# Loading the first data in order of need, placing B12 without reuse, and finishing the last visit product by product

**Profile.** The page is one execution under the profiler, slowest core; times in us unless marked ns, Lnnn a source line. Parts: engine busy times, 40 slices in busy tenths (PEclk is TensorE's granted clock), DMA queues, the critical chain, the costliest instruction groups (busy, mean ns, idle before and its releaser), DMA issues.

```text
span 930.7 us, 14409 instructions
## 1 busy us (share of the span) xinstructions
PE 903.7 (97%) x3988; PEld 741.4 (80%) x3988; DVE 758.1 (81%) x1134; ACT 652.5 (70%) x890; POOL 201.9 (22%) x284
## 2 busy tenths in 40 slices
PE   6999999999999999999999999999999999999994
PEld 5778888888888888887778888888888888888883
DVE  6666788887979797898766798898988988889875
ACT  4777666666667666676777786777867778677774
POOL 3112213131222222131113113122131221312102
PEclk7999999999999999999999999999999999999997
DMA  9997979999797979799988997989989899898932
GB/s 150 146 126 100 106 83 119 88 118 106 100 105 101 105 101 106 99 139 123 181 108 98 128 156 90 139 117 125 151 99 136 118 123 151 101 135 120 120 93 102
DMA packets 100283, 109.67 MB, mean 118 GB/s; under 512 B 6944, under 2 KB 97312, under 8 KB 99104
## 3 DMA queue, kind: packets, MB, share of 16 engines
q0 software_dynamic: 71648, 74.47, 82.6%
q1 hardware_dynamic: 28336, 34.61, 12.0%
q10 hardware_dynamic: 272, 0.26, 0.1%
HBM read 293.86 MB, written 16.78 MB: 334 GB/s over the span
## 4 chain that ended last, share of the span: by engine, by line
PE 91%; ACT 4%; DMA 3%; issue 1%; DVE 0%; SPq 0%; POOLq 0%; POOL 0%; ACTq 0%
PE acc L389 76%; PE acc L357 9%; PE acc L334 3%; PE acc L336 3%; DMA x_raw<-x 2%; ACT s_ring L485 1%; ACT t_parts L457 1%; DMA edges<-c_first 1%; ACT s_ring L470 0%; ACT t_parts L462 0%; ACT last_std L533 0%; ACT b L447 0%; ACT edges L525 0%; SPq L259 0%; ACT p_copies L493 0%
## 5 line engine op out<-in xcount | busy, mean ns | idle before, releaser
L389 PE MATMUL acc<-s_ring,t_parts 128*128 128x512 f32 x3136 | 735.9, 394 | 0.0
L389 PEld LDWEIGHTS acc<-s_ring,t_parts 128*128 128x128 f32 x3136 | 588.0, 188 | 124.0 <-DVE s_ring L671 0.8
L671 DVE TENSOR_TENSOR s_ring<-edges 128x1536 fp32r<-128x1536 uint8 x224 | 393.3, 1756 | 104.2 <-PE acc L389 89.8
L478 ACT ACTIVATE s_ring<-edges 128x1024 fp32r<-128x1024 uint8 x224 | 237.2, 1059 | 161.4 <-PE acc L389 91.0
L213 POOL DMA_DIRECT2D edges<-adj x256 | 184.3, 728 | 634.2 <-DVE deg_bytes L680 356.8
L470 ACT ACTIVATE s_ring<-edges 128x1024 fp32r<-128x1024 uint8 x256 | 267.9, 1046 | 4.1 <-PE acc L389 2.5
L357 PE MATMUL acc<-s_ring,t_parts 128*128 128x512 f32 x384 | 104.6, 403 | 9.9 <-ACT s_ring L485 7.7
L680 DVE TENSOR_TENSOR deg_bytes<-deg_bytes,edges 128x512 uint16 (+1 forms) x256 | 107.4, 420 | 1.7
L357 PEld LDWEIGHTS acc<-s_ring,t_parts 128*128 128x128 f32 x384 | 73.1, 193 | 30.8 <-ACT s_ring L485 13.5
L665 DVE TENSOR_TENSOR edges<-edges 128x1024 uint16<-128x1024 uint16 x128 | 87.7, 685 | 3.9 <-DMA edges<-adj 3.0
L517 ACT ACTIVATE x_raw<-rows,neg_mean 128x256 f32<-128x256 f32 x56 | 28.6, 510 | 54.0 <-DVE neg_mean L735 54.0
(11 more groups left out here) (54 smaller groups left out, 317.2 us busy)
## 6 DMA issues: line engine op xcount, KB each, us to landing
edges<-adj POOLq DMA_DIRECT2D x256, 256.0 KB, 10.5
x_raw<-x SPq DMA_DIRECT2D x32, 256.0 KB, 7.4
c_first<-c_sb SPq DMA_DIRECT2D x8, 1024.0 KB, 3.9
x_raw<-x SPq DMA_DIRECT2D x56, 128.0 KB, 7.0
c_sb<-c_first POOLq DMA_DIRECT2D x14, 512.0 KB, 7.0
out<-rows SPq DMA_DIRECT2D x56, 128.0 KB, 5.9
edges<-c_first SPq DMA_DIRECT2D x1, 1024.0 KB, 7.3
out<-edges SPq DMA_DIRECT2D x8, 128.0 KB, 1.7
```

The source lines that it names most:

```text
L389: done = nc.tensor.matmul(acc[b][:, :], t_parts[:, t, part * PRODUCTS + f, :], s_ring[:, ring, s, :], start=(t == 0 and part == 0), stop=( ...
L478: nc.scalar.activation(s_ring[:, ring, S1:A22 + 1, :], edges[:, slot, 2:5:2, :], ACT.Copy).then_inc(converted, 1)
L671: nc.vector.tensor_tensor(s_ring[:, ring, S3:S4 + 1, :], edges[:, slot, 1:4, :], edges[:, slot, 0:3, :], ALU.subtract).then_inc(subtracted, 1)
```

**Old kernel.**

| | us |
|---|---|
| Time, median of 3 runs (lowest to highest) | 931.31 (930.56 to 932.64) |
| Profiled execution: its own time / its span | 932.43 / 930.7 |
| TensorE matmuls busy | 903.7 (97%) |
| VectorE, ScalarE, GpSimd busy | 758.1, 652.5, 201.9 |
| First pair of x landed and used, at | 4.62 |
| Warm-up matmuls, from | 3.34, for 4.40 |
| First matmul of the adjacency, at | 9.95 |
| First visit, middle of its third and of its fifth step, at | 25.66 and 33.65 |
| Last seven-product matmuls end, at | 907.26 |
| First scaling of a tile of the last chunk, at | 916.17 |
| Transfer share of the edge queue and of the x queue | 82.6% and 12.0% of 16 engines |

**Reference program.**

```python
a = adj.astype(float32)
deg = sum(a, axis=0)
agg = einsum('ji,jd->id', a, x) / deg[:, None]
y = x + relu(einsum('id,kd->ik', agg, U))
out = (y - mean(y)) / sqrt(var(y) + 1e-5)      # over the last axis
```

**Patch.** The two constants are set first on GpSimd, and the memset that the warm-up waits for goes ahead of the larger one. The edges of the first step come in two loads, and the edge loads of steps 1 to 3 wait for the pairs of x before them. B12 has a place of its own for each step (four in `b12`, the others in blocks of `s_ring` that a plain visit does not use), so it waits for no earlier step. The splits of B and of the T are counted by semaphores of their own, the sums are double-buffered, and the order of work in the first visit is changed. The last visit makes its last two steps product by product; VectorE then combines each product as it ends, in an order of its own. The last `c_first` and x are loaded from GpSimd's queue, which has no stores ahead of them. In the last chunk the square roots are taken for two tiles at once, and VectorE normalises the last tile. The diff, cut to its core:

```diff
-    B12_RING = 4
+    LAST_HALVES = 6, 11
+    LAST_DONE = {P1: 3, P2: 4, P6: 6, P5: 8, P3: 10, P7: 12, P4: 14}
+    B12_OWN, B12_RING = 4, 6
...
+        def sums_of(g):
+            return sums[:, slots_of(g, 2)]
...
-        b12 = sbuf("b12", [P, B12_RING, 2, P], fp32r)
+        b12 = sbuf("b12", [P, B12_OWN, 2, P], fp32r)
+        def b12_places(first, count):
+            if first < B12_OWN:
+                return b12[:, first:first + count]
+            ring, k = (first - B12_OWN) // B12_RING, (first - B12_OWN) % B12_RING
+            return s_ring[:, ring, S3:S4 + 1, :].rearrange("p b c -> p (b c)").rearrange(
+                "p (k h d) -> p k h d", h=2, d=P)[:, k:k + count]
...
+            def load_last():
+                half = TILES // 2
+                pool.wait_ge(b_ready, SPLITS * len(GROUPS))
+                pool.wait_ge(t_summed, 3 * len(GROUPS))
+                pool.dma_start(x_last_first, x_last_tiles[:, half:]).then_inc(x_last_loaded, 16)
+                pool.wait_ge(deg_widened, LAST)
+                pool.dma_start(x_last_second, x_last_tiles[:, :half]).then_inc(x_last_loaded, 16)
+                used = (VISITS - 1) * STEPS + STEPS - SLOTS + FREED
+                pool.wait_ge(converted, 2 * used)
+                pool.wait_ge(counted, used)
+                pool.dma_start(c_last, c_first[LAST]).then_inc(c_last_loaded, 16)
...
-            for t in range(SLOTS):
-                load_edges(0, t, t, False)
             nc.gpsimd.memset(ones[:, :], 1.0).then_inc(consts_ready, 1)
             nc.gpsimd.memset(eps[:, :], EPS).then_inc(consts_ready, 1)
+            for k in (1, 0):
+                pool.dma_start(edges[:, 0, k:k + 5:4, :], adj[0:2 * P, k * H:(k + 1) * H].rearrange(
+                    "(q p) c -> p q c", p=P)).then_inc(first_half_loaded if k else edges_loaded[0], 16)
+            for t in range(1, SLOTS):
+                if t <= 3:
+                    pool.wait_ge(*loads_of(t - 1))
+                load_edges(0, t, t, False)
...
+            load_last()
+            for m in range(TILES - 1):
...
+            def wait_raw(g):
+                sp.wait_ge(t_summed, 3 * g + 3)
+                sp.wait_ge(b_ready, SPLITS * g + SPLITS)
             for g in PASS_GROUPS[0]:
+                if g == 2:
+                    sp.wait_ge(first_half_loaded, 16)
                 if g > 2:
-                    sp.wait_ge(t_ready, SPLITS * (g - 1 if g > 3 else 2))
+                    wait_raw(g - 2 if g > 3 else 1)
                 load_pairs(g)
...
-            pe.wait_ge(deg_cleared, 1)
+            pe.wait_ge(idle_cleared, 1)
...
-                for t in range(STEPS):
+            def visit(v, plain, after_plain=False, c_done=None, first=False, sweep=0):
+                steps = [(t, b) for t in range(STEPS - sweep) for b in range(PRODUCTS)]
+                for first in ((P1, P2), (P6,), (P5,), (P3,), (P7,), (P4,)):
+                    steps += [(t, b) for t in range(STEPS - sweep, STEPS) for b in first]
+                for t, b in steps:
...
-            pe.wait_ge(copied, VISITS * COPIES)
+            pe.wait_ge(copied, VISITS * COPIES - 2)
             for m in range(TILES):
                 if m == 0:
-                    pe.wait_ge(last_combined, 1)
+                    pe.wait_ge(last_sums, LAST_HALVES[0])
                 if m == TILES // 2:
-                    pe.wait_ge(last_combined, 2)
-                if m == P6 or m == P7:
-                    pe.wait_ge(combined, (VISITS - 1) * COMBINES + {P6: 2, P7: 3}[m])
+                    pe.wait_ge(last_sums, LAST_HALVES[1])
...
-                if pair % STEPS >= B12_RING:
-                    act.wait_ge(multiplied, products(pair // STEPS * CHUNKS, pair % STEPS + count - 1 - B12_RING, 7))
-                nc.scalar.activation(b12[:, slots_of(g, B12_RING), 0, :], x_raw[:, slots_of(g, RAWS), RAW_B12, :],
-                                     ACT.Copy).then_inc(t_high, 1)
+                if pair >= STEPS + B12_OWN:
+                    ring = (pair % STEPS - B12_OWN) // B12_RING
+                    act.wait_ge(multiplied, products(LAST, STEPS - RING + ring, 7))
...
-            def find_std_last(m):
-                tile, one = LAST * TILES + m, slice(m % 2, m % 2 + 1)
-                act.wait_ge(mean_step, MEAN_STEPS * tile + MEAN_STEPS)
+            def sum_squares_last(m):
+                act.wait_ge(mean_step, MEAN_STEPS * (LAST * TILES + m) + MEAN_STEPS)
                 nc.scalar.activation(x_last(m), rows_last[:, m], ACT.Square, bias=last_mean[:, m:m + 1],
-                                     accum_out=sum_sq[:, one]).then_inc(squares_summed, 1)
-                act.wait_ge(squares_summed, tile + 1)
-                nc.scalar.activation(last_std[:, m:m + 1], sum_sq[:, one], ACT.Sqrt, bias=eps[:, :],
+                                     accum_out=last_sq[:, m:m + 1]).then_inc(squares_summed, 1)
+            def find_std_last(k):
+                two = slice(2 * k, 2 * k + 2)
+                act.wait_ge(squares_summed, LAST * TILES + 2 * k + 2)
+                nc.scalar.activation(last_std[:, two], last_sq[:, two], ACT.Sqrt, bias=eps[:, :],
                                      scale=1.0 / D).then_inc(std_ready, 1)
...
+                    if v == 0 and t < 4:
+                        for late in {1: [0], 2: [1], 3: [2]}.get(t, []):
+                            split_sums(late)
+                        convert_other(v, t, t >= RING)
+                        for early in [t + 1] if t < 3 else []:
+                            split_b12(early)
+                            split_blocks(early)
+                        if t == 3:
+                            split_sums(3)
+                        continue
+                    if g is not None and t % 2 == 1:
+                        split_sums(g)
+                    convert_other(v, t, before or t >= RING)
                     if g is not None and t % 2 == 0:
                         split_b12(g)
                         split_blocks(g)
...
-            nc.vector.memset(deg_bytes[:, :, :].bitcast(mybir.dt.uint32), 0)
-            nc.vector.memset(c_sb[:, 0, 0:P], 0.0).then_inc(deg_cleared, 1)
+            nc.vector.memset(c_sb[:, 0, 0:P], 0.0).then_inc(idle_cleared, 1)
+            nc.vector.memset(deg_bytes[:, :, :].bitcast(mybir.dt.uint32), 0).then_inc(deg_cleared, 1)
...
-                if g:
-                    dve.wait_ge(t_ready, SPLITS * g)
+                if g > 1:
+                    dve.wait_ge(t_ready, g)
...
+            def combine_last():
+                done = products(VISITS - 1, STEPS - RING, 0)
+                copies = (VISITS - 1) * COPIES
+                dve.wait_ge(copied, copies + 1)
+                dve.wait_ge(multiplied, done + LAST_DONE[P2])
+                nc.vector.tensor_tensor(c_sb[:, C11], acc[P2][:, :], c_sb[:, C12], ALU.add).then_inc(last_sums, 1)
+                dve.wait_ge(multiplied, done + LAST_DONE[P6])
+                nc.vector.tensor_tensor(c_sb[:, C22], acc[P6][:, :], c_sb[:, C12], ALU.add).then_inc(last_sums, 1)
                 dve.wait_ge(c_last_loaded, 16)
-                dve.wait_ge(combined, (VISITS - 1) * COMBINES + count)
-                nc.vector.tensor_tensor(c_sb[:, half:half + 2], c_sb[:, half:half + 2], c_last[:, half:half + 2],
-                                        ALU.add).then_inc(last_combined, 1)
+                dve.wait_ge(last_sums, 1)
+                nc.vector.tensor_tensor(c_sb[:, C11], c_sb[:, C11], c_last[:, C11], ALU.add).then_inc(last_sums, 1)
+                dve.wait_ge(last_sums, 2)
+                nc.vector.tensor_tensor(c_last[:, C12], c_last[:, C12], c_sb[:, C22], ALU.add).then_inc(last_sums, 1)
+                dve.wait_ge(copied, copies + 2)
+                dve.wait_ge(last_sums, 4)
+                nc.vector.tensor_tensor(c_last[:, C12], c_last[:, C12], p_copies[:, 0],
+                                        ALU.add).then_inc(last_sums, 1)
+                dve.wait_ge(multiplied, done + LAST_DONE[P3])
+                dve.wait_ge(last_sums, 5)
+                nc.vector.tensor_tensor(c_sb[:, C12], acc[P3][:, :], c_last[:, C12], ALU.add).then_inc(last_sums, 1)
+                dve.wait_ge(multiplied, done + LAST_DONE[P7])
+                nc.vector.tensor_tensor(c_sb[:, C21], acc[P7][:, :], c_sb[:, C22], ALU.add).then_inc(last_sums, 1)
+                nc.vector.tensor_tensor(c_last[:, C22], c_last[:, C22], p_copies[:, 0],
+                                        ALU.add).then_inc(last_sums, 1)
+                dve.wait_ge(last_sums, 7)
+                nc.vector.tensor_tensor(c_last[:, C21], c_last[:, C21], c_sb[:, C21],
+                                        ALU.add).then_inc(last_sums, 1)
+                dve.wait_ge(last_sums, 8)
+                nc.vector.tensor_tensor(c_sb[:, C22], c_sb[:, C21], c_last[:, C22], ALU.add).then_inc(last_sums, 1)
+                dve.wait_ge(multiplied, done + LAST_DONE[P4])
+                dve.wait_ge(last_sums, 10)
```

(116 more changed lines are left out.)

36 lines of the change are left out of this document (17 added, 19 removed).

**Outcome.** The changed kernel takes 921.44 us (median of 4 runs, 920.34 to 923.05), beside 930.93 us (929.17 to 932.64): a ratio of 0.99, with a 95% interval of 0.9876 to 0.9924. It is faster by 9.5 us, inside the stated range but close to its end, and the time did not come from where most of it was expected.

A forecast was written before the change was run, and what follows sets the result against it. TensorE was taken to bound nearly the whole span, so only its waits and lower-clock stretches could give time: 10 us kept from the first and second plain visits plus 6 in the tail, together 16, for 915 us, 909 to 922 likely.

The forecast's parts named there:

- A 1 MB load behind the stores holds the projection: Tail: the projection waits until 913.38 for a load issued at 904.65; from GpSimd's queue it lands before the last matmul.
- VectorE sets the pace with eleven additions: Tail: additions of up to 0.69 us run from about 903.5 to 911, while projections begin near 908 at full clock.
- the tail gives 6 us: Tail: first scaling at about 911.3 rather than 916.2, paired roots about 0.15 us per tile; 6 us counted.
- About 1 us in the second plain visit: Second plain visit: idle time behind ScalarE's second conversion, after a B12 split waiting for the step before; 1 us gained.
- The first visit gives 5.3 us in its first 13: First visit, 10 to 23 us: 33 matmuls take 13 us, but 7.7 us at the next stretch's 0.234 us each.
- 3.3 of later idle time: First visit, next stretch of 48.70 us: TensorE idles 3.3 us, recurring behind ScalarE's second conversion; counted as gain.
- 2.5 of an earlier start: First visit: early constants, a smaller first load and earlier warm-up start the first step about 2.5 us sooner.
- the term of 10: Both plain visits: 10 of 12 us kept, because transfers are already saturated and edges run ahead only as they allow.
- The strongest way to slower: First visit at lower clock, drained edge ring stalls next visits over 10 us more than tail saves; slower had chance 0.03.

**Why the prediction was right in its range and wrong in its sum.**

The forecast was 915 us, from 909 to 922; measured were 921.44 us, 9.5 us less than before. The main cause of the gain is the tail after the last big matmul, which fell from 23.44 to 15.24 us. Within it the cause is the 1 MB load of the first pass's last block: with that load (and the two x loads before it) put on GpSimd's queue alone, in the kernel before, the tail took 18.2 us and the kernel 925.13 us, a ratio of 0.9945 (0.9926 to 0.9964).

- *A 1 MB load behind the stores holds the projection.* Right. It was issued at 904.65 before, and VectorE's addition stood 3.15 us for it; after, it was issued at 880.36, and no addition waited.
- *VectorE sets the pace with eleven additions, and the tail gives 6 us.* The mechanism was right, the size too small: 8.2 us. Counted from the end of the last matmul, the additions were forecast from -3.8 to about +3.7 us and ran from -4.3 to +3.1. The stretch after the first scaling, where about 1 us was counted, fell from 14.53 us (916.17 to 930.7) to 11.96 (907.74 to 919.7). With the loads moved alone it took 12.35 already, so the paired roots had little part in it. Some of it is the clock: before, TensorE had stood idle for 4.9 us, and the first projections went at a granted clock of 0.50, half their later pace. The product order is worth 2.2 us, since with the last two steps made in the usual order the tail was 17.4 us. The remaining 0.8 us, by subtraction, are the paired roots, the new order of additions and the last tile on VectorE; these were not tried apart.
- *About 1 us in the second plain visit.* Right in kind, too small: 3.4 us. With B12 in places of its own all six stalls of 0.44 us behind ScalarE's conversion there are gone; only the wait for a copy at its start grew, from 0.5 to 1.5 us. A stall cost more than the 0.44 us listed: with one, two steps took 7.99 us (445.29 to 453.28 before), without one they take 7.25 (443.11 to 450.36 after). Six times 0.74, less the 1.0 us of the copy, is the 3.4.
- *The first visit gives 5.3 us in its first 13 (the lower clock, and 1.7 us of waiting), 3.3 of later idle time and 2.5 of an earlier start; with the 1 us above, 10 of 12 us are kept.* This step failed, and with it most of the term of 10: the first visit ended at 79.38 us instead of 79.15, and the two plain visits together gave 3.1 us. By the medians it was less still: 11.2 us were gained behind the first visit and 9.5 in all, so the first visit became about 1.7 us longer, an estimate. The earlier start came (1.5 us), and the old stalls of 5.0 us went, but 7.2 us of new waits came in their place, and the time lost beside the waits stayed (5.9 us, now 5.5): the lower clock only moved, to 0.50 from 30 to 35 us, behind the new stalls. The sum took the waits to be the engines' own, which a better order removes. Under the new ones lie late data: 2.9 of the 7.2 us were waits for x groups 2 and 4 and 0.5 for the edges of step 3. The other 3.8 stood behind the sums of x groups 2 and 3. Their x was there by 20.05, but VectorE, in order, stood until 22.24 for the edges of step 3 before it began them. The edges of step 3 were now held for x group 2, itself held for the first edges, and the transfers fell to a share of 0.53 between 15 and 20 us; then seven edge loads went out at once, ahead of what was needed, and x group 4 took from 25.81 to 37.1 us to land.
- *The strongest way to slower: edge loads held back behind x starve the saturated start, for about 935 us.* This mechanism did appear and took what the first visit was to give; it did not reach the next visits, which run from the first to the second plain visit without a wait, as before. Its price was not added up rightly: stalls of 10 us more than the tail saves are 941 us, and 935 would be stalls of 10 us less the tail's 6.

What the runs settle of this loss: letting edges run only four steps ahead in the first visit gave 4.1 us (917.36 us; the visit ended at 74.30 us, and the waits halved to 3.6 us). Of these, 2.9 us are placed: an execution without the limit that had come as far by the same time (30.50 us against 30.62) then stood 2.7 us behind x group 4, and that stall is gone with the limit. Taking the hold off x group 2 gave about 3 us (918.51 us); taking the hold off the edges of step 3 gave 1.2 (920.21 us), not clear of the spread, because x group 2 then landed later. Both of the better two together gave no more (917.16 us): x group 3 then came late, at 23.30, although the edges were limited, and why is open. Open is the rest, too: even the best first visit is 7.7 us over 8.30 + 58.3. Of that 3.6 us are waits, the longest of 2.5 us behind ScalarE, which stands for the sums of group 2 ahead of a conversion. Where x group 2 was issued early, and the edges of step 3 landed by 18.2 us, this stall was gone, but x group 3 came late in its place; an order without either was not tried. The other 4.1 us lie, by subtraction, in what each stall costs beside its listed wait and in stretches that ran partly at the lower of the two levels of 1.2 and 2.4 GHz (a granted clock of 0.72 on average from 10 to 15 us, 0.66 from 25 to 30).

**What to carry to other kernels.**

Before counting a stall of a conversion as won, look for what the same engine would wait for next; where transfers are saturated, that is likely the data, and a new order of loads only helps if each load may overtake what is needed later. A deep prefetch ring is bought at the start with the bandwidth of the loads that are needed first: limit it until the pipeline is filled (4.1 us here). In a tail with nothing to hide it, first move loads out of queues that hold stores (5.2 us here), then reorder the last products (2.2 us).

**What was not expected of the hardware.**

The same code of the first visit ended 2.9 us apart in two executions: at 79.15 us in the kernel before, and at 76.26 in the one that differs only in its last loads. The first made 33 matmuls between 10 and 23 us, at a granted clock of 0.56 to 0.64, the second 41 at 0.87, with nearly the same waits (5.0 and 4.9 us). The changed kernel's first visit, too, ended at 79.38 us in one execution and at 77.22 in another whose only difference lay in the last visit. So a gain of 2 or 3 us in such a start is not to be read from one profile of each kernel. The medians tell more: behind the first visit, the executions with the changed code differ by only 0.1 us (840.2 to 840.3 in five of them).

Loads on two queues slowed each other: 512 KB of x, issued at 7.21 us while edge loads were under way, were there only at 16.58 us, and with edges limited to four steps ahead the median x load fell from 7.8 to 4.8 us. Bytes do not tell what a load costs the others. The queues of the changed kernel in the first 80 us, edges first, then x (packets, MB, share of the time of 16 engines):

```profile
q0 software_dynamic: 6692, 6.20, 85.2%
q1 hardware_dynamic: 4352, 4.20, 18.1%
```

Per byte landed, the edges, which are narrowed from int32 to uint8 on the way, held the transfer engines about three times as long as x. The Trainium skill, in "DMA: Bandwidth & Descriptors", section "Queues, rings and completion order", says that each DMA engine takes turns between its queues packet by packet; the slow x loads beside a full edge queue agree with that, but no run here shows the turns themselves.

When the wait before the projections shrank from 4.9 to 1.9 us (the kernel before with its last loads moved), with 0.85 us more ahead of the degree sums, their pairs still took 1.06 us at first, at a granted clock of 0.50 from 908 to 910 us. In the changed kernel, whose projections followed the matmuls at once, they took 0.59 at 1.00. They did so, too, with its last products in the usual order, where TensorE waited 0.36 us before the degree sums and 1.53 before the projections.
